# Softmax denominators and masked-key weights as 32x32 numbers through DRAM, with the attention written out pair by pair

**Trace summary.** How to read it: one execution, slowest core, us unless ns; L and a number is a source line. 1 busy time by engine, 2 the same in 40 slices (tenths; PEclk the granted TensorE clock), 3 DMA queues, 4 the chain that set the end, 5 groups by cost and what they waited for, 6 DMA issues and landing times. The chain is left out here.

```text
span 2925.1 us, 38808 instructions
## 1 busy us (share of the span) xinstructions
PE 2514.2 (86%) x10364; PEld 1247.1 (43%) x10364; DVE 1892.0 (65%) x4369; ACT 792.6 (27%) x1060; POOL 1268.0 (43%) x1124
## 2 busy tenths in 40 slices
PE   4589898989999898989898989898989893787787
PEld 3234444444434343434343444444444442665664
DVE  3666776768686867676767676776767683435435
ACT  1113232323333232323232323333323330101101
POOL 0016464646464555546463736464646360011010
PEclk8669999999999999999999999999999996988998
DMA  4331323222223232323223231313222225120120
GB/s 130 110 88 53 91 60 75 67 69 67 70 65 87 61 84 63 85 51 84 70 66 76 59 87 49 94 50 86 67 69 67 69 67 169 72 86 14 72 86 14
DMA packets 176692, 215.46 MB, mean 74 GB/s; under 512 B 76817, under 2 KB 94417, under 8 KB 176593
## 3 DMA queue, kind: packets, MB, share of 16 engines
q1 hardware_dynamic: 176592, 214.57, 28.0%
HBM read 80.48 MB, written 26.74 MB: 37 GB/s over the span
## 5 line engine op out<-in xcount | busy, mean ns | idle before, releaser
L534 POOL TENSOR_TENSOR acc<-acc,probs 128x512 f32<-128x512 f32 (+1 forms) x960 | 1084.4, 1162 | 566.8 <-ACT probs L754 564.8
L624 PE MATMUL ps_s<-qq,kk 128*128 128x512 f32 (+3 forms) x1284 | 654.6, 510 | 56.5 <-ACT probs L754 38.2
L754 ACT ACTIVATE probs<-ps_s 128x1024 f32<-128x1024 f32 (+2 forms) x640 | 552.6, 897 | 420.5 <-PE ps_s L626 272.0
L802 DVE TENSOR_REDUCE partial<-ps_bg 128x1 f32<-128x512 f32 x816 | 548.0, 685 | 136.7 <-PE ps_bg L565 129.8
L565 PE MATMUL ps_bg<-k_bf,q_pad 128*128 128x512 bf16 (+3 forms) x1360 | 521.2, 384 | 130.0 <-DVE partial L802 80.4
L645 PE MATMUL ps_o<-probs,v 128*64 128x512 f32 (+3 forms) x2560 | 608.4, 567 | 0.0
L626 PE MATMUL ps_s<-qm,kl 128*128 128x512 f32 (+3 forms) x1284 | 481.6, 375 | 0.0
L552 PE MATMUL ps_bg<-xs,w_in 128*128 128x512 f32 x816 | 390.1, 603 | 22.5 <-DMA xs<-xn_turned 17.8
L565 PEld LDWEIGHTS ps_bg<-k_bf,q_pad 128*128 128x128 bf16 x1360 | 136.2, 100 | 615.9 <-DVE partial L802 324.8
L527 POOL TENSOR_TENSOR acc<-probs 128x512 f32<-128x512 f32 x96 | 120.7, 1278 | 544.0 <-ACT probs L754 544.0
L624 PEld LDWEIGHTS ps_s<-qq,kk 128*128 128x128 f32 x1284 | 258.1, 201 | 224.4 <-ACT probs L754 112.9
(11 more groups left out here) (108 smaller groups left out, 2112.7 us busy)
## 6 DMA issues: line engine op xcount, KB each, us to landing
xs<-xn_turned SPq DMA_DIRECT2D x70, 512.0 KB, 3.7
kk<-hi_k SPq DMA_DIRECT2D x272, 128.0 KB, 2.4
c_o_in<-heads_turned SPq DMA_DIRECT2D x10, 2048.0 KB, 7.9
qq<-hi_q SPq DMA_DIRECT2D x136, 128.0 KB, 2.4
qq<-lo_q SPq DMA_DIRECT2D x136, 128.0 KB, 2.4
qm<-hi_q SPq DMA_DIRECT2D x136, 128.0 KB, 2.4
kl<-lo_k SPq DMA_DIRECT2D x136, 128.0 KB, 2.4
heads_turned<-o_out SPq DMA_DIRECT2D x64, 256.0 KB, 2.0
```

Source lines behind the costliest of these rows:

```text
L534: g.tensor_tensor(acc[h][:, group % 2, q0:q0 + w], acc[h][:, group % 2, q0:q0 + w], probs[h][:, t % NP_SLOTS, at:at + w], ALU.add).then_in ...
L624: pe.matmul(out, kk[h][:, kb * P:(kb + 1) * P], qq[h][:, q], start=True, stop=False, skip_group_check=True)
L754: nc.scalar.activation(probs[h][:, t % NP_SLOTS, 0:width], ps_s[:, h, 0:width], ACT.Exp, scale=SCORE_SCALE).then_inc(p_ready, 1)
L802: e.reduce_max(to, ps_bg[:, n % 2, 0:w], AX.X).then_inc(max_read, 1)
```

**Starting point.**

| what | value |
|---|---|
| median of 3 runs | 2928.91 us (2927.09 to 2936.23) |
| profiled execution, its own time | 2926.89 us |
| span in the trace | 2925.1 us, granted TensorE clock 0.92 |
| TensorE busy | 2514.2 us (86%) |
| VectorE busy | 1892.0 us (65%) |
| ScalarE busy | 792.6 us (27%) |
| GpSimd busy | 1268.0 us (43%) |
| mean DMA rate | 74 GB/s, instruction queue 0.73 MB |
| L645, weighted values | first start 203.7 us, last 2432.4 us |
| L838, num out of PSUM | last start 2434.8 us |
| L754, exp, waited for L602 (group 0's sums) | 38.5 us in all |
| L624, scores, waited for L754 (exp) | 38.2 us in all, 31 times |
| L716, ScalarE's 128x512 copy out of PSUM | 583 ns each |

**Task.**

```python
# B, S, D, N, H = 2, 2048, 256, 16, 64
keys = jnp.einsum('bse,neh->bsnh', residual, W_key) + Bias_key
queries = jnp.einsum('bse,neh->bsnh', residual, W_query) + Bias_query
values = jnp.einsum('bse,neh->bsnh', residual, W_values) + Bias_values
scores = jnp.einsum('bknh,bqnh->bnqk', keys, queries) / jnp.sqrt(jnp.asarray(H, scores_dtype(residual)))
causal_mask = q_idx < k_idx
scores = jnp.where(causal_mask[None, None, :, :], jnp.asarray(EPS, scores.dtype), scores)  # EPS = 1e-10
probs = jax.nn.softmax(scores, axis=3)
weighted = jnp.einsum('bnqk,bknh->bqnh', probs, values)
out = jnp.einsum('bqnh,nhe->bqe', weighted, W_output) + Bias_output
...
x = x + _L0_attn_ref(_layernorm(x, axis=-1), ...)
x = x + _L0_ffn_ref(_layernorm(x, axis=-1), ...)
```

**Patch.** The maximum's weight exp(min(0, ...)) is now worked out by ScalarE on 8x128 numbers when the maxima are taken (Relu, then Exp), stored to DRAM, and read back twice: broadcast to 128x512 for the numerator, and folded to 32 partitions for the denominator, where GpSimd multiplies it by the number of masked keys. The group's sums are copied out of PSUM by ScalarE, two rows of them are folded by DMA to 32x(2x16), VectorE adds and inverts that, and the inverse goes to DRAM and back as a 128x512 broadcast. The spread matmuls are gone. All engines' loops over pairs are unrolled in Python, the last pair's background work is left out, SyncE's program is reordered, and group 3 reads key chunks in the order 2, 3, 1, 0 where it read 1, 2, 3, 0, with the waits on the stacked tiles moved accordingly.

```diff
 def tiles_of(group):
 
-    order = [1, 2, 3, 0] if group == 3 else list(range(group + 1))
+    order = [2, 3, 1, 0] if group == 3 else list(range(group + 1))
...
+FIRST_USE = {c: min(t for t in range(NT) if TILES[t][1][0][0] // 4 == c) for c in GROUPS}
...
-FIN = [("vt", 0, 3), ("bc", 3, 30), ("vt", 3, 50), ("den", 3, 60), ("bc", 2, 68), ("mt", 3, 72), ("vt", 2, 86),
-       ("mt", 2, 96), ("den", 2, 98), ("bc", 1, 101), ("den", 1, 110), ("vt", 1, 112), ("mt", 1, 114),
-       ("bc", 0, 118), ("mt", 0, 119), ("den", 0, SLOTS)]
+FIN = [("vt", 0, 3), ("vt", 3, 50), ("den", 3, 60), ("mt", 3, 72), ("vt", 2, 86), ("mt", 2, 96), ("den", 2, 98),
+       ("den", 1, 110), ("vt", 1, 112), ("mt", 1, 114), ("mt", 0, 119), ("den", 0, SLOTS)]
 NFIN = len(FIN)
+MASKED_SLOT = {3: 30, 2: 68, 1: 101, 0: 118}
+MASKED_DEN_TILE = 6
+INVERT_SLOT = {3: 67, 2: 105, 1: 117, 0: SLOTS + 7}
+NORMAL_SLOT = {3: 75, 2: 113, 1: SLOTS + 5, 0: SLOTS + 15}
...
+def pair_of(i, kind, c):
+
+    return i if kind == "den" else values_pair(i, kind, c)
...
-def attention(nc, xnt, w_qkv, b_qkv, ot):
+def attention(nc, xnt, w_qkv, b_qkv, kept, inverses, ot):
...
-        select = sb("select", [P, 2, P], F32R)
-        keys_after = sb("keys_after", [P, CH])
+        keys_after = sb("keys_after", [32, 4, 2, 16])
...
-        m_row = sb("m_row", [8, 4, P], F32R)
+        rows = sb("rows", [40, 4, P], F32R)
+        m_row, e8 = rows[0:8], rows[32:40].bitcast(F32)
...
-        e0 = sb("e0", [P, CH])
+        e_sq = sb("e_sq", [32, 4, 2, 16])
+        masked_den = sb("masked_den", [32, 2, 4, 2, 16])
+        e0 = sb("e0", [P, 2, CH])
         masked_num = sb("masked_num", [P, CH])
-        masked_den = sb("masked_den", [P, CH])
-        num = sb("num", [P, CH])
-        den = sb("den", [P, CH])
+        num = sb("num", [P, 2, CH])
+        den_rows = sb("den_rows", [P, CH])
+        den_sq = sb("den_sq", [32, 2, 16])
+        total = sb("total", [32, 2, 16])
+        inverse = sb("inverse", [32, 2, 16])
+        scale = sb("scale", [P, 2, CH])
...
         def fin_before(i, k):
-            return NFIN * i + NFIRST + k
+            return NFIN * i + NFIRST + sum(pair_of(i, kind, c) < N for kind, c, at in FIN[:k])
...
+                def install_chunk(j, c):
+
+                    sp.wait_ge(pv_done, START + NT * (j - 1) + LAST_TILE[c] + 1)
+                    install(j, c)
+
+                def keep_masked(j, c):
+
+                    sp.wait_ge(e_ready, START + nth(j, c) + 1)
+                    sp.dma_start(kept[j % 2, c], e8[:, c, :]).then_inc(e_kept, 16)
+
+                def load_masked(i):
+
+                    sp.wait_ge(e_kept, START + 64 * (i + 1))
+                    sp.wait_ge(masked_den_ready, START + i)
+                    sp.dma_start(e_sq[:, :, :, :].rearrange("p g h e -> p (g h) e"),
+                                 kept[i % 2].rearrange("g (h r) t -> (g h) (r t)", h=2).rearrange(
+                                     "a (p e) -> p a e", e=16)).then_inc(e_sq_in, 16)
+
+                def spread_masked(i, c):
+
+                    if nth(i, c) >= 2:
+                        sp.wait_ge(masked_num_ready, START + nth(i, c) - 1)
+                    for h in range(2):
+                        sp.dma_start(e0[64 * h:64 * h + 64, c % 2, :],
+                                     kept[i % 2, c, 4 * h:4 * h + 4].rearrange("r (o t) -> o (r t)", o=1).to_broadcast(
+                                         [64, CH])).then_inc(e0_in[c % 2], 16)
+
+                def take_den(i, c):
+
+                    sp.wait_ge(fin_read, START + fin_before(i, fin_index("den", c)) + 1)
+                    sp.wait_ge(inverse_ready, START + nth(i, c))
+                    for h in range(2):
+                        sp.dma_start(den_sq[:, h, :], den_rows[64 * h:64 * h + 1, :].rearrange("o (p e) -> o p e", e=16)
+                                     ).then_inc(den_sq_in, 16)
+
+                def put_inverse(i, c):
+
+                    sp.wait_ge(inverse_ready, START + nth(i, c) + 1)
+                    sp.dma_start(inverses[c % 2].rearrange("h (p e) -> p h e", e=16), inverse[:, :, :]
+                                 ).then_inc(inverse_kept, 16)
+
+                def spread_inverse(i, c):
+
+                    sp.wait_ge(inverse_kept, START + 16 * (nth(i, c) + 1))
+                    if nth(i, c) >= 2:
+                        sp.wait_ge(o_ready, START + nth(i, c) - 1)
+                    for h in range(2):
+                        sp.dma_start(scale[64 * h:64 * h + 64, c % 2, :],
+                                     inverses[c % 2, h:h + 1].to_broadcast([64, CH])).then_inc(scale_in[c % 2], 16)
+
+                def store_heads(i, c):
+
+                    sp.wait_ge(o_ready, START + nth(i, c) + 1)
+                    sp.dma_start(ot[i // n_pairs, i % n_pairs, 3 - c], o_out[:, c % 2]).then_inc(o_stored[c % 2], 16)
...
-                with sp.Fori(0, N) as i:
-                    for c in PROJ_CHUNKS[2:4]:
-                        load_x(i + 1, c)
-                    load_weights(i + 2)
-                    for c in PROJ_CHUNKS[0:2]:
-                        load_x(i + 2, c)
-                    for c in GROUPS:
-
-                        sp.wait_ge(pv_done, START + NT * i + LAST_TILE[c] + 1)
-                        install(i + 1, c)
-                        install_max(c, fin_before(i, fin_index("mt", c)) + 1)
-                        sp.wait_ge(o_ready, START + 4 * i + (3 - c) + 1)
-                        sp.dma_start(ot[i // n_pairs, i % n_pairs, 3 - c], o_out[:, c % 2]).then_inc(o_stored[c % 2], 16)
+                        keep_masked(0, c)
+                for i in range(N):
+                    more = i + 1 < N
+                    if i:
+                        spread_inverse(i - 1, 1)
+                        install_chunk(i, 0)
+                        take_den(i - 1, 0)
+                        store_heads(i - 1, 1)
+                        put_inverse(i - 1, 0)
+                    if more:
+                        load_x(i + 1, 1)
+                    load_masked(i)
+                    spread_masked(i, 3)
+                    if i:
+                        spread_inverse(i - 1, 0)
+                    spread_masked(i, 2)
+                    if i:
+                        store_heads(i - 1, 0)
+                    if more:
+                        load_x(i + 1, 0)
+                    if i + 2 < N:
+                        load_weights(i + 2)
+                        load_x(i + 2, 3)
+                        load_x(i + 2, 2)
+                    spread_masked(i, 1)
+                    if more:
+                        install_chunk(i + 1, 3)
+                    take_den(i, 3)
+                    put_inverse(i, 3)
+                    spread_inverse(i, 3)
+                    if more:
+                        install_max(3, fin_before(i, fin_index("mt", 3)) + 1)
+                        keep_masked(i + 1, 3)
+                    store_heads(i, 3)
+                    spread_masked(i, 0)
+                    if more:
+                        install_chunk(i + 1, 2)
+                        install_max(2, fin_before(i, fin_index("mt", 2)) + 1)
+                        keep_masked(i + 1, 2)
+                    take_den(i, 2)
+                    put_inverse(i, 2)
+                    spread_inverse(i, 2)
+                    if more:
+                        install_chunk(i + 1, 1)
+                    take_den(i, 1)
+                    store_heads(i, 2)
+                    if more:
+                        install_max(1, fin_before(i, fin_index("mt", 1)) + 1)
+                        keep_masked(i + 1, 1)
+                    put_inverse(i, 1)
...
                     g.affine_select(out=col, in_=col, compare_op=ALU.not_equal, fill=NEVER,
                                     base=-(P - 1), pattern=[[0, 1]], channel_multiplier=1).then_inc(shaped, 1)
-                with pool.Fori(0, N) as i:
+                g.iota(keys_after[:, :, :, :], pattern=[[-CH, 4], [0, 2], [-1, 16]], base=S - 1,
+                       channel_multiplier=-16, allow_small_or_imprecise_dtypes=True).then_inc(after_ready, 1)
+                for i in range(N):
                     n = 0
                     for t in range(LAST_TILE[1] + 1):
                         group, tile = TILES[t]
+                        if t == MASKED_DEN_TILE:
+                            pool.wait_ge(after_ready, START + 1)
+                            pool.wait_ge(e_sq_in, START + 16 * (i + 1))
+                            if i >= 2:
+                                pool.wait_ge(total_ready, START + 4 * (i - 1))
+                            g.tensor_tensor(masked_den[:, i % 2], e_sq[:, :, :, :], keys_after[:, :, :, :],
+                                            ALU.mult).then_inc(masked_den_ready, 1)
                         pool.wait_ge(p_ready, START + 2 * NT * i + 2 * t + 2)
...
-                def spread_max(group, before):
-
-                    pe.wait_ge(fin_read, START + before)
```

(202 more changed lines are left out.)

14 lines of the change are left out of this document (4 added, 10 removed).

**Outcome.** Run time went down by 6.8%.

The changed kernel takes 2732.82 us (median of 4 runs, 2727.5 to 2736.84) against 2932.57 us for the kernel before on the same chip: a ratio of 0.9319, 95% interval 0.9293 to 0.9345, or 200 us less. The forecast was 2775 us, some 155 us off. The reference kernel took between 2927 and 2933 us on the chips used, so a difference between runs on different chips is known to about 5 us. Medians are over fast executions; one slow one of 2812.93 us, at a lower granted clock, is left out of the time of the kernel with three cuts written out.

A forecast was written before the change was run, and what follows sets the result against it. TensorE was taken to bound the attention, idling mostly on VectorE; gains of 53 + 63 + 18 + 48 = 182 us, less about 10 and 6 us of costs, net about 165 us off, gave 2775 us, between 2715 and 2850 us.

The forecast's parts named there:

- a term of 53 us: TensorE's attention path: the spread matmuls, 53.1 us busy, go, and 53 us come off in full.
- The waits for the maxima: TensorE waiting for VectorE to empty two PSUM buffers: without reciprocals in its queue, half of 127 us goes, about 63.
- the DMA work has slack: The change's added DMA and GpSimd work: claimed to have slack, so nothing was charged for it.
- The chunk order: TensorE's wait for the stacked keys: 18.3 us go with the later use of chunks 1 and 0.
- The last pair: Last pair loses its projections and maxima, 54 us, of which about 48 count, its foreground being bound by TensorE.
- Against the change: Costs added: ScalarE's copies at each pair's end, some 10 us; last inverse's DMA trips and first pair's steps, about 6.
- the 6 us for start and end: Last inverse's two more DMA trips and first pair's two more small ScalarE steps: together about 6 us added.
- a term of 10: Pair ends: ScalarE copies group 0's sums before the exp TensorE awaits; 16 copies of 0.58 us, some 10 us.
- the sum of 165 us off: Whole kernel: gains of 53, 63, 18 and 48 us, less the added costs, net about 165 us off.
- two that held in size: The stacked keys' wait, 18 us through later use of chunks 1 and 0, and the last pair's missing work, 48 us.

The follow-up runs named there:

- the kernel with three cuts written out: Kernel before with 4-column reciprocals, chunk order 2, 3, 1, 0, 64-column spread matmuls, attention loops written out, nonexistent pair's background work left out: 2779.4 us, ratio 0.9503.

**Why the prediction came close, and which of its steps did not hold.**

**The main cause of the measured gain is VectorE's queue.** VectorE does its work in order, and in the kernel before the full-width work on denominators and masked weights (16 reciprocals of 128x128, four min, four masked denominators and four additions in a pair) stood ahead of the reductions that free TensorE's two PSUM buffers. With as many reciprocals put back into the changed kernel, on spare numbers, it took 61.6 us more (3.8 us in each steady pair), and with stand-ins for the min and the masked denominator 81.4 us more (5.5 us in each), of the 200 us between the two kernels. Shortening the reciprocals of the kernel before to 4 columns gave 87.7 us (5.5 us in each pair). The changed kernel gained 9.4 us in each. These numbers are not to be added up: each was measured with the others' state fixed.

The forecast was 2775 us, some 155 us off, and 200 us came off. That it was no further out is partly luck: a term of 53 us that brought nothing where it was tried stood in the sum, and a gain of about 60 us by the clock was left out of it.

**The waits for the maxima.** The prediction took half of TensorE's 127 us of waits for VectorE as gone, 63 us. They went from 127.1 to 39.4 us, 88 us less, but a new wait of 48.1 us for the projected queries (4.7 us before) gives 43 us back: net 44 us. It arises because VectorE itself now waits for small transfers: 194.6 us for the folded sums and 134.7 us for the broadcast inverse, mostly in time it has to spare, but once a pair in front of a projection (in one pair 5.94 us for the folded sums, and TensorE 3.47 us behind it). The prediction said that the DMA work has slack; at this one place it has none.

**What the sum left out: the clock.** Twice in a pair, behind one long wait or several short ones, TensorE's granted clock fell from 2.4 to 1.2 GHz for some microseconds: with a wait of 3.81 us in front, the mean over the next 8 us was 0.57, and a matmul that took 0.38 us took 0.61 us. Over 1748 us in the middle of the attention the mean granted clock was 0.95 before and 0.98 after. A mean of 0.95 is a tenth of the time at half speed, a loss of about 7 us in a pair of 140 us; 0.98 is a loss of about 2.6 us in one of 130.6. That is some 4 us of the 9.4 us that a steady pair gained, some 60 us in all (an estimate from clocks rounded to 0.01, so no closer than 15 to 20 us, that takes TensorE as busy at the low clock). The kernel with the short reciprocals bears it out, as it runs the same 7,560 matmuls in its 14 steady pairs as the kernel before: its mean clock rose from 0.95 to 0.98, TensorE's busy time fell from 128.1 to 124.5 us a pair, and its idle time from 11.9 to 10.0 us. There about two thirds of the gain are clock and one third is waiting. The Trainium skill, "TensorE: Matmul & The Clock Gate", section "What's actually happening", says that a gate sets the clock by how busy TensorE has lately been; the windows agree, as the low clocks stand right behind TensorE's gaps.

**The spread matmuls: the step that failed.** The prediction took 53 us of TensorE's busy time (128 matmuls that spread the row maxima) off its path in full. In the kernel before, with them cut to 64 columns alone, the time was 2930.27 us against 2928.29: no change, and the steady pair stayed at 139.95 us. TensorE's waits grew by 35 us instead. With reciprocals of 4 columns and the chunk order 2, 3, 1, 0 as well, the narrow spread still brought nothing (2829.3 us against 2817.2). Here busy time of the busiest engine was not worth its length, as that engine ran into waits for another right behind it. Two reserves: the narrowed matmuls still take 332 of 496 ns, so 21 us of the 53 were tested and not the whole; and no run puts them back into the changed kernel, so what their absence is worth there is not shown.

**The chunk order.** The prediction took the worth of using chunks 1 and 0 later from the 18.3 us that the kernel before waits for the stacked keys. With the old order put back the changed kernel took 26.4 us more and waited 86.8 us for them, where it waits 1.7 us with the new one. So the size was about right, but the wait of before was not its measure: short reciprocals alone raised this wait from 18.3 to 62.8 us (the likely reason is that TensorE reached the next pair sooner and the copies did not), and of the 85 us of waiting that the new order removes from the changed kernel 61 us come back as waits for the projected queries and for exp.

**The last pair.** Predicted were 48 us for its missing projections and maxima, measured 45.9 us. It could have been more: in that pair, with no background work, a VectorE multiplication of two SBUF tiles, 0.69 us at its median, lasted 17.65 us while GpSimd added without a break. TensorE waited 12.7 us behind it. With the loops written out and the last pair's background work left out, and nothing else, the kernel before took 54.5 us less: 42.6 us in the last pair, and about 0.7 us in each steady one, which the prediction had not counted.

**Against the change.** The prediction charged some 16 us (ScalarE's copies at a pair's end, the last round trips, the first pair). The start up to the end of pair 0 became 20.3 us shorter in the trace (4.8 us of it before the first weighted values), and the part behind the last pair 1.5 us shorter, so of the 6 us for start and end nothing shows. TensorE's waits for exp rose from 38.2 to 43.6 us, 5 us for a term of 10.

So the sum of 165 us off was made of one term of 53 us that brought nothing by itself, one of 63 us for waits of which net 44 us went, with the clock's gain beside it left out, and two that held in size. Shown by runs: the reciprocals, the masked operations, the order and the written-out loops. Estimated from the traces: how much of the changed kernel's gain is clock and how much is waiting. Not settled: what the full removal of the spread matmuls gives in the changed kernel, and why the steady pair came back to the same 140.0 us with narrower ones, beyond the waits that rose.

**What to carry to other kernels.**

Look for what stands in an in-order queue ahead of the operation that frees the busiest engine's buffers, and price it with the fall of the clock behind the wait: here cutting VectorE's reciprocals from 230.9 to 34.7 us was worth 87.7 us, while 21 us taken from TensorE's own work were worth nothing. Ask of busy time cut from the busiest engine whether a wait for another engine follows it. When one engine is relieved, look for the next wait at once (the copies of the keys here) and move its use later in the same change.

**What the hardware showed that was not expected.**

A VectorE instruction was held up through a whole chain of GpSimd sums, and not through one of them only. The changed kernel's last pair, VectorE and GpSimd from the timeline:

```profile
2159.30 1.07 DVE L986 TENSOR_TENSOR o_out<-num,scale 128x512 f32<-128x512 f32 x1 [10.49 <-DMA scale<-inverse_sums]
...
2173.81 17.65 DVE L986 TENSOR_TENSOR o_out<-num,scale 128x512 f32<-128x512 f32 x1 [6.27 <-DMA scale<-inverse_sums]
2191.39 0.74 DVE L956 SCALAR_TENSOR_TENSOR masked_num<-v_sum,v_tail,e 128x512 f32<-128x512 f32 x1
```

```profile
2151.39 21.93 POOL L667 TENSOR_TENSOR acc<-acc,probs 128x512 f32<-128x512 f32 x20 [1.37 <-ACT probs L887]
...
2173.71 9.89 POOL L667 TENSOR_TENSOR acc<-acc,probs 128x512 f32<-128x512 f32 x8
2183.57 2.47 POOL L660 TENSOR_TENSOR acc<-probs 128x512 f32<-128x512 f32 x2
2186.01 4.91 POOL L667 TENSOR_TENSOR acc<-acc,probs 128x512 f32<-128x512 f32 x4
```

The multiplication of 17.65 us starts 0.1 us after the first of 14 GpSimd operations and ends 0.5 us after the last one. The same happens in the last pair of other written-out kernels, and not only to multiplications: in the kernel before with the loops written out and the last pair's background work left out, the min of 128x512 numbers, 0.43 us at its median, took 22.69 us, and in the changed kernel with the old chunk order an addition of 32x32 numbers took 25.24 us. It does not happen each time: amid 20 sums in a row the same multiplication took 1.07 us (first row). What decides it is not settled.

The program with its attention written out holds the instructions of each of the 16 pairs, where the looped one holds one pair's, and shows no cost of that in the steady pairs: in the kernel before so written out they took 139.27 us in place of 139.96.
